# The order of TensorE's work around the query sums in the third attention layer, and an inverse square root in 8 operations

**Profiler page.** The page is one execution under the profiler, slowest core; times in us unless marked ns, Lnnn a source line. Parts: engine busy times, 40 slices in busy tenths (PEclk is TensorE's granted clock), DMA queues, the critical chain, the costliest instruction groups (busy, mean ns, idle before and its releaser), DMA issues.

```text
span 2933.8 us, 45790 instructions
## 1 busy us (share of the span) xinstructions
PE 2730.7 (93%) x14480; PEld 2287.2 (78%) x14480; DVE 1775.0 (61%) x3557; ACT 1114.9 (38%) x3084; POOL 826.3 (28%) x707
## 2 busy tenths in 40 slices
PE   7987999999999998878888888889999999999998
PEld 5875888888888886667777777778878888888886
DVE  5766544644644556667888788855562555555556
ACT  3532333333333332135555555521123444444442
POOL 5011432442433332232222222235533222212200
PEclk8998999999999999989999999999999999999999
DMA  5000111110111111110010100111111100000000
GB/s 145 11 36 29 47 36 33 46 43 25 52 41 32 46 40 30 37 36 22 29 29 25 29 29 25 29 37 58 58 47 40 30 27 26 26 27 26 27 8 29
DMA packets 59805, 106.17 MB, mean 36 GB/s; under 512 B 7184, under 2 KB 11536, under 8 KB 59536
## 3 DMA queue, kind: packets, MB, share of 16 engines
q1 hardware_dynamic: 56448, 96.49, 11.4%
q10 hardware_dynamic: 3216, 7.81, 0.7%
HBM read 100.09 MB, written 2.10 MB: 35 GB/s over the span
## 4 chain that ended last, share of the span: by engine, by line
PE 82%; DVE 10%; ACT 3%; issue 3%; DMA 0%; ACTq 0%; POOL 0%; DVEq 0%; POOLq 0%
PE four L599 47%; PE outp L599 23%; PE value L599 7%; PE turned L945 3%; DVE nt L1563 2%; PE turned L721 1%; DVE nt L1565 1%; DVE a_lo L1924 1%; DVE sq L1745 1%; DVE part L1749 1%; ACT a_hi L1217 1%; DVE stats L1591 1%; ACT qT L1217 1%; DVE x L1829 1%; DVE xt_lo L1620 1%
## 5 line engine op out<-in xcount | busy, mean ns | idle before, releaser
L570 POOL TENSOR_TENSOR w_hi<-raw,zero 128x512 fp32r<-128x512 f32 x347 | 370.6, 1068 | 1955.3 <-PE four L599 693.5
L1829 DVE SCALAR_TENSOR_TENSOR x<-outp,g_inv,x 128x512 f32<-128x512 f32 x768 | 555.0, 748 | 416.0 <-PE outp L599 415.3
L574 POOL TENSOR_TENSOR w_lo<-raw,w_hi 128x512 fp32r<-128x512 f32 x352 | 454.2, 1290 | 31.9 <-ACT w_hi L1217 4.6
L599 PE MATMUL four<-xt_hi,w_lo 128*128 128x512 f32 x1024 | 426.0, 416 | 13.6 <-DVE xt_lo L1620 13.6
L599 PE MATMUL four<-xt_lo,w_hi 128*128 128x512 f32 x1024 | 407.5, 398 | 0.0
L599 PE MATMUL four<-xt_hi,w_hi 128*128 128x512 f32 x1024 | 407.2, 398 | 0.0
L599 PE MATMUL outp<-w_hi,a_lo 128*128 128x512 f32 x800 | 324.7, 406 | 46.0 <-DVE a_lo L1924 37.7
L599 PE MATMUL outp<-w_hi,a_hi 128*128 128x512 f32 x800 | 317.9, 397 | 0.0
L599 PE MATMUL outp<-w_lo,a_hi 128*128 128x512 f32 x800 | 316.0, 395 | 0.0
L1422 ACT ACTIVATE probs<-probs,top 128x128 f32<-128x128 f32 x512 | 199.6, 391 | 233.0 <-DVE top L1873 125.8
L1217 ACT ACTIVATE pT<-turned 128x512 f32<-128x512 f32 x320 | 192.4, 601 | 238.8 <-PE turned L945 180.9
(11 more groups left out here) (267 smaller groups left out, 4573.4 us busy)
## 6 DMA issues: line engine op xcount, KB each, us to landing
raw<-in_stream SPq DMA_DIRECT2D x352, 256.0 KB, 2.6
ctx_raw<-in_ctx_t ACTq DMA_DIRECT2D x4, 512.0 KB, 6.1
x<-in_x_in ACTq DMA_DIRECT2D x2, 1024.0 KB, 11.9
kz<-kT SPq DMA_DIRECT2D x32, 64.0 KB, 2.7
pb<-in_position_bias ACTq DMA_DIRECT2D x1, 2048.0 KB, 8.2
out<-x SPq DMA_DIRECT2D x8, 256.0 KB, 2.0
qw<-in_qweight ACTq DMA_DIRECT2D x1, 768.0 KB, 3.8
ln_w<-in_ln_weight ACTq DMA_DIRECT2D x1, 256.0 KB, 2.6
```

What stands on the lines that cost most here:

```text
L570: pool.tensor_tensor(w_hi[:, k, :], raw[:, k % RAW, :], zero[:, :].to_broadcast([P, D]), ALU.add)\
L574: pool.tensor_tensor(w_lo[:, k, :], raw[:, k % RAW, :], f32(w_hi[:, k, :]), ALU.subtract)\
L599: m = pe.matmul(out_, l, r, start=start, stop=stop, skip_group_check=True)
L1829: dve.scalar_tensor_tensor(out=x[:, b, :], in0=O[no_f(k) % 2][:, :], scalar=scale, in1=x[:, b, :], op0=ALU.mult, op1=ALU.add)\
```

**Old kernel.**

- median of three runs: 2932.36 us (2932.28 to 2932.41)
- the profiled execution: its own time, its span: 2935.63 us, 2933.8 us
- busy share of the span: TensorE 93%, VectorE 61%, ScalarE 38%, GpSimd 28%
- the chain that ended last: TensorE 82%, VectorE 10%, ScalarE 3%, issue 3%
- TensorE busy in 1400 to 1900 us (five windows of 100 us): 84.7 to 86.9 us each
- VectorE busy in the same windows: 79.6 to 82.7 us each
- granted TensorE clock in them: 0.98 to 1.00
- first multiplication of a Newton round, 8 columns, 96 times in the attention: 153 / 157 / 1144 ns (least, median, most)

**Task.**

```python
def rmsnorm(x, w, eps=EPS):
    xf = x.astype(jnp.float32)
    var = jnp.mean(xf * xf, axis=-1, keepdims=True)
    return w * (xf * jax.lax.rsqrt(var + eps)).astype(x.dtype)
q = (hidden_states @ q_proj_w.T).reshape(B, Q, NUM_HEADS, HEAD_DIM).transpose(0, 2, 1, 3)
k = (cross_attention_states @ k_proj_w.T).reshape(B, KV, NUM_KV_HEADS, HEAD_DIM).transpose(0, 2, 1, 3)
v = (cross_attention_states @ v_proj_w.T).reshape(B, KV, NUM_KV_HEADS, HEAD_DIM).transpose(0, 2, 1, 3)
...
q = rmsnorm(q, q_norm_w)
k = rmsnorm(k, k_norm_w)
scores = jnp.einsum('bhqd,bhkd->bhqk', q, k) * scale + attention_mask
attn = jax.nn.softmax(scores.astype(jnp.float32), axis=-1).astype(q.dtype)
out = jnp.einsum('bhqk,bhkd->bqhd', attn, v) ...
return out @ o_proj_w.T
```

**Change tried.** It has three parts. On TensorE, the projection of a step is in three parts (one, two and one of the four input blocks) where it was in two (three and one); the first part stands ahead of the folding matmul and the first two output tiles. The inverse square root takes 8 operations where it took 11, for every user of it. On VectorE, the small operations stand at other places of the odd step, and two of them come after the subtraction that makes `a_lo`.

```diff
         if self.name == "L2":
-            return [("q", 1 - t, 0, KT - 1), ("q", 1 - t, KT - 1, 1)]
+            return [("q", 1 - t, 0, 1), ("q", 1 - t, 1, KT - 2), ("q", 1 - t, KT - 1, 1)]
...
-        RSQRT = 11
+        RSQRT = 8
...
-                    if n == 2 and L.sums_head(k):
+                    if n == 2 and L.sums_head(k) and not L.parts(k):
                         q_squares(L.sums_head, k, it)
                     for no, (kind, hf, kt, kts) in enumerate(L.parts(k)):
-                        if n == 2 and L.has_O(k):
-                            output(k - L.lag_o, it, range(2 * no, 2 * no + 2))
+                        if n == 2 and no and L.has_O(k):
+                            output(k - L.lag_o, it, range(2 * no - 2, 2 * no))
+                        if no == 1 and n == 2 and L.sums_head(k):
+                            q_squares(L.sums_head, k, it)
...
                 if j == 0:
-                    return dve.tensor_scalar(t.bitcast(I32), v.bitcast(I32), 1, None, ALU.logical_shift_right)
-                if j == 1:
-                    return dve.tensor_scalar(y.bitcast(I32), t.bitcast(I32), -1.0, float(0x5F3759DF),
+                    return dve.tensor_scalar(y.bitcast(I32), v.bitcast(I32), -0.5, float(0x5F3759DF),
                                              ALU.mult, ALU.add)
-                if j % 3 == 2:
+                if j in (1, 5):
                     return dve.tensor_tensor(t, y, y, ALU.mult)
-                if j % 3 == 0:
-                    return dve.scalar_tensor_tensor(out=t, in0=t, scalar=-0.5, in1=v, op0=ALU.mult, op1=ALU.mult)
-                return dve.scalar_tensor_tensor(out=y, in0=t, scalar=1.5, in1=y, op0=ALU.add, op1=ALU.mult)
+                if j == 2:
+                    return dve.tensor_tensor(t, t, v, ALU.mult)
+                if j == 3:
+                    return dve.scalar_tensor_tensor(out=t, in0=t, scalar=-10.0 / 3.0, in1=t,
+                                                    op0=ALU.add, op1=ALU.mult)
+                if j == 4:
+                    return dve.scalar_tensor_tensor(out=y, in0=t, scalar=5.0, in1=y, op0=ALU.add, op1=ALU.mult)
+                if j == 6:
+                    return dve.scalar_tensor_tensor(out=t, in0=t, scalar=-0.5 * 0.375 ** 3, in1=v,
+                                                    op0=ALU.mult, op1=ALU.mult)
+                return dve.scalar_tensor_tensor(out=y, in0=t, scalar=1.5 * 0.375, in1=y, op0=ALU.add, op1=ALU.mult)
...
                                               ALU.add).then_inc(s["seen"], 1)
-                            small(0, 2)
                             dve.wait_ge(s["seen"], at(L, lambda i: i + 1, k, it))
                             dve.tensor_reduce(top[:, k % 2, :], pr, AX_X, ALU.max, negate=True).then_inc(s["top"], 1)
...
-                        small(2)
                     if n == 2 and k < L.NU and L.has_O(k):
-                        add_tiles(k, it, range(2), lambda j: small(3 + j))
+                        add_tiles(k, it, range(2), lambda j: small(j))
                     elif n == 2 and k < L.NU:
-                        small(3, 5)
+                        small(0, 2)
...
                     dve.reciprocal(inv[:, u % 2, 0:rows], sums[:, u % 2, 0:rows]).then_inc(s["inv"], 1)
-                    small(5, 7)
+                    small(2)
...
                         if n == 2 and k < L.NU:
-                            add_tiles(k, it, range(2, B), lambda j: small(5 + j))
+                            small(3, 6)
+                            add_tiles(k, it, range(2, B), lambda j: small(4 + j))
                         else:
                             add_tiles(k, it)
                     elif n == 2 and k < L.NU:
-                        small(7, 9)
-                    small(9, STEPS)
+                        small(3, 8)
                     if L.has_V(k):
...
                         dve.tensor_tensor(buf["a_lo"][:, 0:w], V[:, 0:w], f32(buf["a_hi"][:, 0:w]),
                                           ALU.subtract).then_inc(s["a_lo"], 1)
+                    small(8, STEPS)
```

**Outcome.** Run time went down by 2.5%.

The changed kernel takes 2858.55 us (median of four runs, 2856.65 to 2861.34) against 2932.39 us before in the same comparison: 73.8 us less, a ratio of 0.9745 (95% interval 0.9729 to 0.9762). The profiled execution has a span of 2856.2 us against 2933.8 us, 77.6 us less.

A forecast was written before the change was run, and what follows sets the result against it. TensorE and VectorE bound the third attention together by handing work over at two places a pair. 0.7 + 1.05 - 0.8, nearly 1.0 us, times 32 pairs about 31 us, plus about 6 us: 37 us, giving 2895 us (2878 to 2912).

The forecast's parts named there:

- the two waits it named as the limit: Third attention, TensorE, 1300 to 1900 us: 48.1 us for query sums (odd steps), 32.6 us for a_lo (even steps).
- In odd steps three projection matmuls fill 0.70 us of the 1.5 us that TensorE waits for the sums.: Third attention, ahead of the folding matmul: the wait shrinks, nothing needed comes later, 0.7 us gained a pair.
- the wait of 1.05 us for it goes: Even steps, first output tile: a_lo 1 to 1.4 us sooner, projection matmuls cover the rest, 1.05 us gained a pair.
- A new wait of 0.6 to 1.0 us for the first add to x comes in even steps.: Third output tile waits until the first is added to x; only six projection matmuls, 1.4 us, stand between output pairs.
- the 0.8 us that the sum used: Loss a pair subtracted for the new wait of 0.6 to 1.0 us in even steps.
- Three operations of roughly 0.2 us less in the layer norms and key norms are worth about 6 us.: Shorter inverse square root, where layer norms and key norms are exposed: three operations of roughly 0.2 us, about 6 us.
- The way to a slower kernel: Operations next to a_lo held up to 1.1 us twice a pair, costing 1.3 us more than gained: about 2965 us; slower 0.03.

The follow-up runs named there:

- the order that the prediction assumed: Changed kernel with the folding matmul between the first projection block and the first two output tiles, not behind them: 2873.79 us, ratio 0.9805 (three runs).

**Why the prediction was wrong.**

The main cause of the measured outcome: TensorE no longer stands waiting for the sums of squares of the queries in odd steps. Before, it reached the small matmul that folds them over the partitions 1.5 us too early, and, as it works in program order, stood there with twelve output and twelve projection matmuls behind it that did not need the sums. In the changed kernel nine of these run first, and the wait fell from 48.1 to 1.5 us. With this matmul moved behind the first two output tiles and nothing else changed, the kernel took 2898.0 us against 2932.5, and the 64 steps of the third attention (first to last query transpose) 39.8 us less, out of the 64.2 us that the whole change gains there.

The rest of the 64.2 us comes out of three more kernels, each one change further than the last: 8.5 us for the projection block ahead of the output tiles, 14.2 us for the inverse square root in 8 operations instead of 11, and 1.7 us for the new places of the small operations. Taken out of the changed kernel alone, the block ahead is worth 4.8 us. The 1.7 and the 4.8 us are not clear of noise in the times of the kernels. In a typical pair of steps, an even and an odd one, the same four changes take 18.93 us to 17.74, 17.45, 17.05 and 16.90. The 8 operations also gain about 13 us ahead of these steps.

Of the 39.8 us, 3.1 us came by way of TensorE's clock. In the profile of the kernel before, two of the pairs took 20.46 and 20.47 us. In them, in 1410 to 1420 and in 1640 to 1650 us, the granted clock was 0.83 of full speed, and the output and projection matmuls between 1644.6 and 1647.6 us started 0.43 us apart instead of 0.23: the lower of the clock's two levels, 1.2 GHz. TensorE had stood for the sums just before, with 1.63 us of idle time up to 1643.03 us. Past the first four steps such pairs are found only in the profiles of the two kernels that keep the full wait for the sums (three in the changed kernel with TensorE's old order); whether the wait brings them about, one profile of each does not show.

The prediction took 2895 us, with 2878 to 2912, for faster; measured were 2858.6 us. The direction and the two waits it named as the limit were right. Its steps:

- **In odd steps three projection matmuls fill 0.70 us of the 1.5 us that TensorE waits for the sums.** This is the step that failed, by misreading the diff: in the new loop the call for the output tiles stands ahead of the folding matmul, so nine matmuls (about 2.1 us) come before it and the whole wait goes. It is the largest part of what the forecast missed. A kernel with the order that the prediction assumed took 2873.8 us, and its 64 steps 17.7 us more than the changed kernel's. There the three matmuls did cover 0.77 us of the wait (1.77 us before, 1.00 us left, counted as below).
- **In even steps a_lo, the low part of the split attended values, comes sooner and the wait of 1.05 us for it goes.** Right: 32.6 us fell to 3.0, all of it behind the 64 steps. But the wait was under-sized, and so was that of the odd steps. A matmul's idle time is counted from the modelled end of the last one. In the profile a matmul lasts 0.40 us while the next starts 0.23 us after it, so about 0.2 us of every wait is hidden. In the profiled pair of the kernel before, idle times of 1.54 and 1.07 us stand against these gaps in the weight loads:

```profile
1605.20 0.30 PEld L599 LDWEIGHTS four<-part,fold 128*128 128x128 f32 x2 [1.77 <-DVE part L1749]
...
1614.54 0.19 PEld L599 LDWEIGHTS outp<-w_hi,a_lo 128*128 128x128 f32 x1 [1.31 <-issue]
```

  They sum to 3.08 us a pair where the prediction had 2.55.
- **A new wait of 0.6 to 1.0 us for the first add to x comes in even steps.** The mechanism is there, at the low end of this size and below the 0.8 us that the sum used. In the kernel after:

```profile
1603.41 0.39 PE L599 MATMUL four<-xt_hi,w_hi 128*128 128x512 f32 x1
1604.27 0.51 PE L599 MATMUL outp<-w_hi,a_lo 128*128 128x512 f32 x1 [0.47 <-DVE x L1837]
```

  The two start 0.86 us apart where 0.23 is usual, so 0.63 us are lost, of which 0.47 are shown as idle. With the order that the prediction assumed it was 0.55 us (0.40 shown as idle). That kernel gained 1.34 us in a typical pair (18.93 to 17.59), where 0.95 was forecast: 3.08 us of waits went, 1.00 us for the sums and 0.55 us for x came, and there are two more interruptions of TensorE's stream, at 0.1 us each. This is some 12 us of the 16 by which its 64 steps beat the forecast (46.5 us gained, about 31 forecast), and 3.1 us are the two pairs at the lower clock.
- **Three operations of roughly 0.2 us less in the layer norms and key norms are worth about 6 us.** Mis-sized: 12.8 us are gained ahead of the first query transpose. The four kernels with 8 operations and one change undone start it at 1278.8 to 1280.7 us, the two with 11 operations at 1294.6 and 1296.7. The forecast of 6 us is ten inverse square roots at 0.6 us; there are 17, nine for layer norms and eight for the key norms. From the first to the last key square 5.9 us are gained. Where the chain of waits passes an inverse square root of the key norms, it runs through every operation of it, at a pitch of 0.20 us. In the kernel before it passes five of the eight (from 1237 to 1258 us it runs through TensorE), in the kernel after all eight. Operations of these that were held beside GpSimd's work cost it 9.2 us before and 7.5 us after, so part of the gain is less holding.
- **The way to a slower kernel: small operations beside a_lo are held by GpSimd, which splits the streamed weights into w_hi and w_lo.** The prediction had holds of up to 1.1 us twice in a pair; in the profiled pair of the kernel before they were 1.13 and 0.64 us. The holds are there in the changed kernel too (0.81 us for one operation and 0.77 us for another in the profiled odd step, where the unhindered ones take 0.16), and a_lo starts as the second ends. They cost little, because the projection block on TensorE covers that time: no idle time before a matmul is put down to a_lo in the 64 steps, and in the profiled pair the first output matmul starts 0.35 us behind the one before it, where 0.23 is usual.

The Trainium skill, "SBUF — State Buffer", section "Who interferes with whom", says that a VectorE instruction with two SBUF inputs contends with a GpSimd instruction that reads SBUF, and that `tensor_tensor` with both inputs in SBUF is such a one. The traces agree as far as they go: the operations held beside w_lo (1.13 us before, 0.77 us after, median 0.16) have two SBUF inputs and end within 0.02 us of GpSimd's w_lo, while a_lo, with one input in PSUM, takes 0.69 us (from 1608.30) in the middle of another such split (1608.22 to 1609.51), and 0.68 us where it meets none but the last 0.06 us of one. That a shared port is the means, no run here isolates.

**What to carry to other kernels.**

An engine that works in program order pays a late operand with everything that stands behind it: put the instruction that needs it behind as much independent work as its wait is long, and read the loop of the diff line by line to count that work before sizing the gain. A small matmul of 0.3 us in the wrong place cost 40 us here, more than the 27 us that three operations fewer in every inverse square root gave. Size TensorE's waits by the time between the starts of two matmuls, or by the idle time of its weight loads behind transposes, and not by the idle time before the matmul alone. Where a chain of tiny operations is shortened, list every place where it is exposed.

**What the runs showed that was not expected.**

- The first matmul after a wait or after the fp32 transposes or fold is followed by the next only 0.32 to 0.34 us later (1608.61 to 1608.93, 1604.27 to 1604.61 in the kernel after), where the pitch is 0.23 us otherwise. Each interruption of the stream costs about 0.1 us beside its wait.
- Moving the small operations, the first two of them away from between mask and maximum, was worth little (1.7 us in 64 steps, 0.15 us in a typical pair), although with them there VectorE stands 0.2 us for the fold (`pick` at 1600.00 in the kernel with TensorE's order alone) and the maximum comes later.
